# C-B and B taken from their banks inside the setup's chain of sums, and the first step's projections ahead of its decay differences

**Profiler page.** The page is one execution under the profiler, slowest core; times in us unless marked ns, Lnnn a source line. Parts: engine busy times, 40 slices in busy tenths (PEclk is TensorE's granted clock), DMA queues, the critical chain, the costliest instruction groups (busy, mean ns, idle before and its releaser), DMA issues.

```text
span 1756.2 us, 27873 instructions
## 1 busy us (share of the span) xinstructions
PE 1630.4 (93%) x10944; PEld 964.5 (55%) x10944; DVE 1480.3 (84%) x2073; ACT 1121.6 (64%) x1584; POOL 884.7 (50%) x431
## 2 busy tenths in 40 slices
PE   4478899999999999999999999999999999999745
PEld 2245566555665566555665566555665566555422
DVE  5859888888888888888888888888888888899688
ACT  3356676677666776667666776677666776667223
POOL 2114444664456644764456644764456644673353
PEclk8789999999999999999999999999999999999977
DMA  3042122121312222121212222112211221111201
GB/s 110 8 131 68 50 62 66 57 62 32 91 44 68 62 62 61 50 62 42 80 46 67 62 63 60 54 59 58 74 50 52 62 62 54 57 52 48 95 1 48
DMA packets 51466, 104.97 MB, mean 60 GB/s; under 512 B 16264, under 2 KB 19976, under 8 KB 51336
## 3 DMA queue, kind: packets, MB, share of 16 engines
q1 hardware_dynamic: 51336, 103.19, 20.1%
HBM read 97.98 MB, written 4.98 MB: 59 GB/s over the span
## 4 chain that ended last, share of the span: by engine, by line
PE 76%; DVE 14%; issue 4%; ACT 4%; DMA 1%; POOL 0%; SPq 0%; ACTq 0%; DVEq 0%
PE pa L429 19%; PE pa L431 18%; PE pa L430 18%; PE pd L534 6%; PE pb L581 5%; PE pb L611 5%; PE pb L567 2%; PE pc L519 2%; DVE bcT L989 2%; DVE st L1166 2%; DVE xT L989 2%; DVE gl L1118 1%; PE pa L621 1%; DVE hp L1236 1%; DVE acc L959 1%
## 5 line engine op out<-in xcount | busy, mean ns | idle before, releaser
L989 DVE SCALAR_TENSOR_TENSOR xT<-xpad,par,xT 128x1024 f32<-128x1024 f32 x192 | 431.3, 2246 | 6.7 <-ACT xT L767 2.2
L429 PE MATMUL pa<-hs,ws 128*128 128x512 bf16 x1024 | 394.0, 385 | 7.8 <-ACT bcT L744 7.7
L431 PE MATMUL pa<-hs,ws 128*128 128x512 bf16 x1024 | 393.4, 384 | 0.0
L430 PE MATMUL pa<-hs,ws 128*128 128x512 bf16 x1024 | 393.3, 384 | 0.0
L1379 POOL TENSOR_TENSOR yt<-yt,eb 128x896 f32<-128x896 f32 x64 | 133.5, 2086 | 444.7 <-DVE eb L1039 444.7
L1384 POOL TENSOR_TENSOR ys<-yt,ys 128x1024 bf16<-128x1024 f32 x64 | 150.0, 2344 | 208.9 <-ACT ys L790 208.8
L1118 DVE TENSOR_TENSOR gl<-pc,cbm 128x512 f32<-128x512 f32 x256 | 171.8, 683 | 45.2 <-ACT pc L811 45.2
L429 PE MATMUL pa<-wo,ys 128*128 128x512 bf16 x512 | 197.0, 385 | 12.0 <-DVE accg L1051 4.1
L848 ACT ACTIVATE zT<-pa 128x512 f32<-128x512 f32 x128 | 76.1, 598 | 201.1 <-PE pa L431 201.0
L1356 POOL TENSOR_TENSOR ws<-raw,ws 128x1024 bf16<-128x1024 f32 x65 | 143.4, 2206 | 118.4 <-ACT ws L733 118.4
L430 PE MATMUL pa<-wo,ys 128*128 128x512 bf16 x512 | 196.2, 383 | 0.0
(11 more groups left out here) (168 smaller groups left out, 2974.5 us busy)
## 6 DMA issues: line engine op xcount, KB each, us to landing
raw<-in_w_sets SPq DMA_DIRECT2D x65, 512.0 KB, 3.6
eb<-ecs_dram SPq DMA_DIRECT2D x128, 256.0 KB, 4.1
rawo<-in_wo_w SPq DMA_DIRECT2D x64, 256.0 KB, 3.5
bcraw<-in_bc_w SPq DMA_DIRECT2D x16, 256.0 KB, 2.7
accg<-in_hT SPq DMA_DIRECT2D x2, 1024.0 KB, 6.3
csl<-cs_dram SPq DMA_DIRECT2D x128, 6.0 KB
csr<-cs_dram SPq DMA_DIRECT2D x128, 6.0 KB
hs<-in_hidden SPq DMA_DIRECT2D x1, 2048.0 KB, 11.7
```

The costliest lines, as they stand in the source:

```text
L429: pe.matmul(out, lhi, rhi, start=start, stop=False)
L430: pe.matmul(out, lhi, rlo, start=False, stop=False)
L431: return pe.matmul(out, llo, rhi, start=False, stop=stop)
L989: dve.scalar_tensor_tensor(dst, xpad[:, i:i + L], taps[:, i:i + 1], dst, ALU.mult, ALU.add).then_inc(ev_sem, 1)
```

**Old kernel.**

| what | us |
|---|---|
| median of 3 runs | 1757.23 |
| profiled execution, its own time | 1757.98 |
| span of its trace | 1756.2 |
| TensorE busy in the span | 1630.4 (93%) |
| VectorE busy | 1480.3 (84%) |
| ScalarE busy | 1121.6 (64%) |
| end of x's first convolution on VectorE | 72.2 |
| the three parts in `csp` written by ScalarE | 74.2, 80.3, 82.7 |
| head factors in `hpx` finished by VectorE | 83.6 |
| `hp` loads issued | 87.07 to 90.46 |
| bulk store of `hp_dram` issued | 90.50 |
| first step's x projections on TensorE | 98.3 to about 106 |
| first step's z projections | 107.2 to about 112.5 |

**Reference program.**

```python
zxbcdt = hidden_states @ in_proj_w.T              # 1024 x 512 times 512 x (8192 + 10240 + 128)
xBC = silu(conv4(xBC) + conv_b)                   # causal, 4 taps, per channel; gives x, B, C
dt = softplus(dt + dt_bias)
Adt = -exp(A_log) * dt
A_cumsum = cumsum(Adt within a chunk)
L = exp(segment_sum(Adt))                         # decay between two tokens of a chunk
Gm = einsum('bcihn,bcjhn->bhcij', C, B)           # "C-B"
Y_diag = einsum('bhcij,bcjhd->bcihd', Gm * L, x * dt)
states = einsum('bckhn,bhck,bckhd->bchdn', B, decay_states, x * dt)
# the states are carried from chunk to chunk
Y_off = einsum('bckhn,bchdn,bhck->bckhd', C, states, exp(A_cumsum))
y = (Y_diag + Y_off + D * x) * silu(gate)
out = (y * rsqrt(mean over the group of y*y + eps) * norm_w) @ out_proj_w.T
```

**Modification.** VectorE takes C-B (`cb_take`) right after x's first convolution, and ScalarE takes the transposed B (`bn_take`) after the chunk factors' exponential; both stood at the end of the setup. SyncE stores each part of the sums as it is written, then issues the `hp` loads, then reloads the first step's sums; the exponentials' store has its own semaphore and comes after that reload, the bulk `hp_dram` store after it. In the first step x and z projections come before the first two differences on TensorE, and ScalarE takes x from both banks before its first two decays. What each instruction computes stays as it was.

```diff
@@ constants @@
-        SETUP_ACT_W, SETUP_ACT_ABS, SETUP_ACT_A, SETUP_ACT_CHUNK, SETUP_ACT_R1, SETUP_ACT = (
-            3, 4, 6, 8, 10, 12)
+        SETUP_ACT_W, SETUP_ACT_ABS, SETUP_ACT_A, SETUP_ACT_CS0, SETUP_ACT_CHUNK = 3, 4, 6, 7, 8
+        SETUP_ACT_R1, SETUP_ACT_CS, SETUP_ACT = 10, 11, 12
@@ SyncE, end of the setup @@
-                    sp.wait_ge(s_dve, SETUP_DVE_HP)
-                    sp.wait_ge(s_act, SETUP_ACT)
-
                     for i in range(SPLITS):
+                        sp.wait_ge(s_act, (SETUP_ACT_CS0, SETUP_ACT_R1, SETUP_ACT_CS)[i])
                         sp.dma_start(cs_dram[:, i * HPG:(i + 1) * HPG, :],
                                      csp[:, i, :]).then_inc(s_cs, 16)
-                    sp.dma_start(ecs_dram.rearrange("g h t -> (g h) t"), sq[:]).then_inc(s_cs, 16)
+                    sp.wait_ge(s_dve, SETUP_DVE_HP)
                     sp.dma_start(hp[:, 0:2], hpx[:, 0, 0:2]).then_inc(hp_in, 16)
                     sp.dma_start(hp[:, 2], hpx[:, 0, 2]).then_inc(hpc_in, 16)
+                    sp.wait_ge(s_pool, 5)
+                    sp.wait_ge(s_cs, 16 * SPLITS)
+                    load_cs(0, 0)
+                    sp.wait_ge(s_act, SETUP_ACT)
+                    sp.dma_start(ecs_dram.rearrange("g h t -> (g h) t"), sq[:]).then_inc(s_ecs, 16)
+                    load_cs(0, 1)
                     sp.dma_start(hp_dram[:, :, 0:3].rearrange("g p k c h -> p g (k c h)"),
                                  hpx.rearrange("p g k c h -> p g (k c h)")).then_inc(s_hp, 16)
-                    sp.wait_ge(s_pool, 5)
-                    sp.wait_ge(s_cs, 16 * (SPLITS + 1))
-                    load_cs(0, 0)
-                    load_cs(0, 1)
@@ SyncE, a step, ahead of the loads of eb @@
-                if not (first and v == 0):
+                if first and v == 0:
+                    sp.wait_ge(s_ecs, 16)
+                else:
                     sp.wait_ge(y_sum.sem, y_sum.at(n - 1))
@@ TensorE, a step @@
-                broadcast(0)
-                broadcast(1)
+                opening = first and v == 0
+                if not opening:
+                    broadcast(0)
+                    broadcast(1)
                 pe.wait_ge(wsplit.sem, wsplit.at(n))
                 for b in range(2):
                     if not (last and v == UPG - 1):
                         project(bank(b, count("x")), w[:, 0, 0], w[:, 1, 0], b).then_inc(bank_full[b], 1)
-                    if b == 0 and not (first and v == 0):
+                    if b == 0 and not opening:
                         y_from_state(g, v, n - 1)
+                if opening:
+                    project_z(0)
+                    project_z(1)
+                    broadcast(0)
+                    broadcast(1)
@@ further down @@
-                project_z(0)
-                project_z(1)
+                if not opening:
+                    project_z(0)
+                    project_z(1)
@@ ScalarE, setup @@
                 A(by_group(2), chunk_group_head(pd[:]), ACT.Exp).then_inc(s_act, 1)
+                bn_take(5)
@@ ScalarE, a step @@
                 if prologue:
-                    bn_take(5)
                     return
@@
-                if v == 0:
-                    act.wait_ge(hp_in, 16 * (g + 1))
-                decay(0)
+                if not (first and v == 0):
+                    decay(0)
@@
                     x_take(n + 1, v + 1, count("x"), 0)
-                decay(1)
+                if not (first and v == 0):
+                    decay(1)
                 if x_next:
                     x_take(n + 1, v + 1, count("x"), 1)
+                if first and v == 0:
+                    decay(0)
+                    decay(1)
@@
                 if first and v == 1:
-                    act.wait_ge(s_cs, 16 * (SPLITS + 1))
+                    act.wait_ge(s_cs, 16 * SPLITS)
+                    act.wait_ge(s_ecs, 16)
@@ VectorE, setup @@
                 x_conv(-1, -1, 3)
+                cb_take(0, 4)
                 dve.wait_ge(s_pe, 3)
@@ VectorE, a step @@
                 if prologue:
-                    cb_take(0, 4)
                     ct_take(0)
                     return
```

More of the change, by code:

```diff
@@ L201, in build @@
                                             sem("s_pool"), sem("s_hp"))
-        s_cs = sem("s_cs")
+        s_cs, s_ecs = sem("s_cs"), sem("s_ecs")
         f_out, f_chain = sem("f_out"), sem("f_chain")
```

**Estimate beforehand.** The setup's serial chain of VectorE, ScalarE and stores sets the time, with TensorE idle. Reload 6.5 us earlier plus 6 us off the stretch gives 12.5, less 0 to 1.8: net about 11.7, so 1745.5 us, range 1741.5 to 1750.

**Outcome.** The kernel now needs 0.87% less time.

The changed kernel took 1743.76 us, the median of 4 runs (1742.02 to 1744.54), against 1757.34 us for the kernel before (4 runs, 1756.82 to 1760.71). The medians lie 13.6 us apart, a ratio of 0.9923; the ratio estimated over the runs is 0.9913, with a 95% interval of 0.9901 to 0.9926. The profiled execution took 1742.02 us, with a span of 1740.2 us; that is the fastest of the four, and the profiled spans lie 16.0 us apart.

A forecast was written before the change was run, and what follows sets the result against it.

The forecast's parts named there:

- Direction: Whole kernel: chances of faster 0.92, same 0.05, slower 0.03.
- mechanism in two halves: Setup's end and first step: sums reloaded 6.5 us earlier, and 6 us less from reload to first scan's end; sum 12.5.
- Reload of the sums: Setup's end: reload waits only for the early-stored sums, starts at about 87, lands at about 91, 6.5 us earlier.
- Projections out of the stretch: First step, reload to end of first state scan: 14.2 us without the projections instead of 20.2, 6 less.
- early takes of C-B and B: Setup: C-B in VectorE's idle time near 72, B's two 0.60 us copies in ScalarE's 1.36 us idle before 77.93.
- The split of GpSimd: First step: GpSimd's weight split probably falls into the convolution rather than the scan, costing 0 to 1.8 us.
- The strongest way to the other side: Reload and first weights queue behind bulk stores, later convolutions all meet GpSimd work: 12 us and more lost, about 1761 us.
- Persistence: Later steps are a chain of TensorE and VectorE work, so a lead gained in the setup should survive.

**Why the prediction was right, and where two steps were off.**

The prediction was 1745.5 us, with a range of 1741.5 to 1750; the kernel took 1743.76. Direction and size hold, and so does the mechanism in two halves. Two steps missed: what the reload of the sums waits for, where another path happened to give nearly the forecast time, and the place of GpSimd's weight split, which came out well by luck.

**The main cause.** Before the change, two things stood in series at the end of the setup that did not depend on each other: a round trip of the cumulative sums through DRAM that also waited for the store of their exponentials, and the x and z projections of the first step. The change overlaps them. The first differences start at 89.06 instead of 97.67 us, and from there to the end of the first scan it takes 13.90 instead of 20.16 us. With the new order of stores alone the kernel took 1748.60 us, against 1757.87 for the kernel before in the same comparison: 9.3 us. With all of the new stores and takes but the old order in the first step it took 1748.92, so the order is worth the last 5 us, down to 1743.76. With the old stores and the rest new it took 1753.29: the takes and the order alone give 4.6 us. The two gains add up to 13.9 us, against 13.6 for the whole change.

**Reload of the sums, 6.5 us earlier.** The prediction let SyncE spend 3.3 us on issuing the two head-factor loads from 83.6, so that the reload is issued at about 87 and lands at about 91. This step missed. The two issues began at 82.57 and took 1.1 us, and then SyncE waited 1.9 us more, until the third part of the sums had landed in DRAM. In the kernel with only the z projections put back behind the differences, the chain of waits has this store from 81.48 to 85.36, 3.88 us, with the reload right behind it. The prediction had no term for this landing. The reload was issued at 85.68, or 86.7 when the 1.02 us are added by which this trace runs ahead of the other from before the change: the forecast 87 nearly came out, by another path, and that is luck. The reload itself was quicker than the 4 us allowed. In the kernel with z put back the differences began as it landed, at 87.80, 2.4 us after its first load was issued; against 97.67 before that is 9.9 us, of which that trace had won 1.2 ahead of the change. So the reload is some 8.7 us earlier, and the term was too small. But in the changed kernel it no longer sets the start: the z projections ran until the differences began, at 89.06, 8.6 us earlier than before, 1.0 us of which the trace had won ahead of the change. Net 7.6 against 6.5.

**Projections out of the stretch, 6 us.** Without the projections between them, the stretch from the differences to the end of the first state scan was forecast at 14.2 us. Measured: 13.90, and before 20.16 where I wrote 20.2. The term holds. Together with the earlier start this makes 13.9 us at the end of the first scan, where the forecast had 12.5 less 0 to 1.8. That the early takes of C-B and B cost nothing holds too: the exponential behind the copies of B starts at 76.91 against 77.93, earlier by just the 1.02 us of the whole trace. Without the early takes, the new order is no gain but a loss: 1752.88 us, against 1748.60 with the new stores alone.

**The split of GpSimd, 0 to 1.8 us against the gain.** GpSimd's part in splitting the next weights into bf16 parts slows a VectorE convolution beside it. I called it probable that this split would now fall into the first step's convolution. This step missed: the split began late, at 100.41, after the end of the convolution, which again took 3.92 us. ScalarE had waited 1.98 us for an output weight, whose load was issued at 92.43, behind the bulk stores, and so made its own part of the split late. Nothing in the change aimed at this: it is luck, worth nearly 2 us. The cost is real elsewhere: with the old stores or with the old takes, the split met the convolution, which took 5.85 and 5.66 us. The Trainium skill, "SBUF — State Buffer", section "SBUF: two separate sides", says that a VectorE instruction with two SBUF inputs and a GpSimd one that reads SBUF exclude each other for a whole instruction. By that rule a scan that reads PSUM should not care, and the traces agree: with the split beside it the scan took 3.02 us, and without it, in the kernel with the old stores, 3.01.

**The strongest way to the other side,** bulk stores delaying weights until the later convolutions all meet GpSimd work, did not come. One weight did come late, but the second step's convolution took 7.90 us, against 8.35 before, and the third's 7.65 against 7.64.

**Persistence.** The lead measured at each of the 64 steps stays at 15.5 to 15.6 us from the second to the 57th, 1.0 of it from ahead of the change. Nothing gives it back until the tail, which took 1.2 us more in the profiled execution; its first 18 us had a granted clock of 0.81 against 0.91 before. The long tail of 115.7 us is also in the traces with the old stores or the old takes, so it does not come with the change as a whole; what sets it stays open. The Trainium skill, "TensorE: Matmul & The Clock Gate", section "What's actually happening", calls the half rate the default that activity lifts; the traces agree in the setup, where in the kernel after the half-clock stretch from 76 to 81 us follows 3.06 idle us. The episode at 1484 to 1488 us of the kernel before is another matter: its granted clock was 0.69, though TensorE had been busy for 4.00 of the 4 us ahead of it; what set it off stays open.

**What to carry to other kernels.**

At a kernel's start, ask of each transfer which values it waits for and of each engine which work it already could do; split a store that waits for the last of several values. Count a store's time to land, here 3.88 us, where a reload waits for it. Overlap needs both ends: here an order that puts projections first gave 5 us on top of early takes and cost 4 us without them, because the banks came free only near 86 us, the differences waited for the projections until 97.50, and GpSimd's split met the convolution. Work ahead of an unavoidable wait can also run at a better clock: the same z projections took 5.2 us ahead of the wait, at a granted clock of 1.00, and 7.6 us behind it, where TensorE had stood idle for 4.56 us and the clock was 0.50 from 88 to 94 us.

**What the runs showed of the hardware that was not expected.**

- Issuing a DMA of the same size took 1.96 us on SyncE's queue behind 1,280 KB of stores issued in the 3.4 us before it, and 0.52 us where the stores had been spread over the 9 us before and the 512 KB one had been put off. The second load went from 1.38 to 0.59 us. With the old stores put back the two took 0.99 and 2.12: the sum is much the same (3.1 against 3.3 us), its division is not.
- The interval from a group's first `yt` operation (VectorE's sum that follows a step's scan) to its second comes in two lengths: in the kernel before, 24.1 and 25.7 us. The one difference of this kind between before and after (1.7 us) goes with a granted clock of 0.69 against 1.00 in the interval's first 4 us. A trace can thus be off its kernel's median by such amounts, and here the profiled spans lie 16.0 us apart where the medians lie 13.6.
